# Attention outputs normalised head by head in their own layout, with the sums of weights carried by transfers

**Trace summary.** How to read it: one execution, slowest core, us unless ns; L and a number is a source line. 1 busy time by engine, 2 the same in 40 slices (tenths; PEclk the granted TensorE clock), 3 DMA queues, 4 the chain that set the end, 5 groups by cost and what they waited for, 6 DMA issues and landing times. The chain is left out here.

```text
span 1062.2 us, 29481 instructions
## 1 busy us (share of the span) xinstructions
PE 1002.8 (94%) x10088; PEld 821.1 (77%) x10088; DVE 867.6 (82%) x1979; ACT 750.1 (71%) x1839; POOL 188.4 (18%) x324
## 2 busy tenths in 40 slices
PE   3799999999999999999999999689999999999997
PEld 2577777777777777777777777368888888888886
DVE  6788888888888888888888886268888888888886
ACT  2277777777777777777777877357777777777775
POOL 4232232232231241241242121100000000000000
PEclk8599999999999999999999999779999999999999
DMA  2312322322322322322322221101111111111111
GB/s 51 95 50 78 89 57 75 89 60 73 91 59 75 90 60 73 89 62 73 86 63 75 79 68 32 36 5 48 48 50 48 46 47 49 50 48 46 47 50 40
DMA packets 115000, 65.03 MB, mean 61 GB/s; under 512 B 74632, under 2 KB 113808, under 8 KB 114860
## 3 DMA queue, kind: packets, MB, share of 16 engines
q1 hardware_dynamic: 114140, 62.94, 21.9%
q10 hardware_dynamic: 720, 0.20, 0.1%
HBM read 15.36 MB, written 16.38 MB: 30 GB/s over the span
## 5 line engine op out<-in xcount | busy, mean ns | idle before, releaser
L745 DVE TENSOR_REDUCE mx<-ps_s 125x2 f32<-125x500 f32 x512 | 333.1, 672 | 85.4 <-PE ps_s L911 83.4
L571 ACT ACTIVATE pt<-ps_st 125x500 f32<-125x500 f32 x512 | 296.7, 596 | 91.7 <-PE ps_st L938 89.7
L1146 ACT ACTIVATE hid<-ps_h,b_sel 128x250 f32<-128x250 f32 x512 | 198.1, 470 | 60.8 <-PE ps_h L1286 60.4
L936 PE MATMUL ps_st<-stacks 100*125 100x250 bf16 x1024 | 233.5, 280 | 1.0 <-ACT pt L571 0.3
L911 PE MATMUL ps_s<-stacks 96*125 96x250 bf16 x1024 | 201.0, 279 | 11.8 <-DVE mx L745 10.2
L938 PE MATMUL ps_st<-bf_consts 125*125 125x125 bf16 x1024 | 198.6, 220 | 0.0
L1286 PE MATMUL ps_h<-xt_all,ws 128*128 128x250 bf16 x1536 | 186.8, 271 | 0.0
L1296 PE MATMUL ps_e<-hid_h,ws 128*128 128x250 bf16 x1024 | 185.2, 270 | 0.2 <-DVE hid_l L1219 0.2
L936 PEld LDWEIGHTS ps_st<-stacks 100*125 100x125 bf16 x1024 | 140.2, 137 | 29.3 <-ACT pt L571 21.3
L1286 PEld LDWEIGHTS ps_h<-xt_all,ws 128*128 x1536 | 149.8, 98 | 16.0 <-issue 0.2
L1219 DVE TENSOR_TENSOR hid_l<-hid,hid_h 128x1000 bf16<-128x1000 f32 x128 | 153.7, 1201 | 4.5
(11 more groups left out here) (176 smaller groups left out, 1363.5 us busy)
## 6 DMA issues: line engine op xcount, KB each, us to landing
stacks<-parts SPq DMA_DIRECT2D x384, 62.5 KB, 2.6
h_rows<-h_all SPq DMA_DIRECT2D x64, 125.0 KB
h_ring<-h_rows SPq DMA_DIRECT2D x64, 125.0 KB
out_h<-out_sb SPq DMA_DIRECT2D x64, 125.0 KB
wf<-in_w SPq DMA_DIRECT2D x16, 256.0 KB, 3.4
xq_rows<-xq SPq DMA_DIRECT2D x48, 62.5 KB
xe_rows<-xe SPq DMA_DIRECT2D x48, 62.5 KB, 2.4
x_raw<-in_x SPq DMA_DIRECT2D x16, 125.0 KB, 3.6
```

The costliest lines, as they stand in the source:

```text
L571: act.activation(pt[0:P, h, :, :].rearrange("p a t -> p (a t)"), ps_st[h % 2][0:P, 0:NT * T], ACT.Exp, scale=LAMBDA).then_inc(s_exp, 1)
L745: dve.tensor_reduce(mx[0:P, h * NT:(h + 1) * NT], ps_s[h % 2][0:P, 0:NT * T].rearrange("p (a t) -> p a t", a=NT), AX_X, ALU.max).then_inc( ...
L936: pe.matmul(dst, head(1, row, h, ROWS_ALL, t * P, P), head(0, row, h, ROWS_ALL, 0, T), start=True, stop=True)
L1146: last = act.activation(hid[:, k, c, :], ps_h[2 * k + half][:, j * T:(j + 1) * T], ACT.Gelu, bias=b1_sel[:, c, k, b:b + 1])
```

**Timings so far.**

| what | before |
|---|---|
| median time | 1064.22 us |
| the profiled execution's own time | 1064.38 us |
| its span | 1062.2 us |
| TensorE matmuls busy | 1002.8 us, 94% |
| VectorE busy | 867.6 us, 82% |
| ScalarE busy | 750.1 us, 71% |
| GpSimd busy | 188.4 us, 18% |
| 352 to 436 us of the span (84 us, attention): PE, DVE, ACT, POOL busy | 81.92, 72.28, 64.23, 25.61 us |
| first and last start of the turn to tokens (256 instructions, 4 a row) | 60.5 and 673.2 us |
| 300 to 468 us: what the issue of `stack` waited for ScalarE's copy of the query and key parts | 46.9 us in 14 waits |
| one set of five `xq_rows` issues (every fourth row) | 438.21 to 442.00 us |

**Computes.**

```python
def _L0_attn_ref(x, w_qkv, w_out, b_out):
    ...
    attn = jnp.einsum('bhqd,bhkd->bhqk', q, k) / math.sqrt(hd)
    ...
    attn = jax.nn.softmax(attn + bias[None, None, :, :], axis=-1)
    out = jnp.einsum('bhqk,bhkd->bqhd', attn, v).reshape(batch, seq_len, hidden)
    return jnp.einsum('bsh,oh->bso', out, w_out) + b_out
```

**Modification.**

- `weigh`'s output is copied to `o_sb` as before, now with two buffers. Its rows of sums (4 rows of 500) go by a transfer to 80 rows of 25 (`weight_sums`), VectorE takes their reciprocals, a second transfer writes these to DRAM (`recip_out`), and a third reads them back, each head's to its 32 rows (`recip_rows`).
- GpSimd multiplies `o_sb` by them (`o_normed`, 128 rows of 500).
- Both turns, ScalarE's copy of the turned output and VectorE's product are gone. `project` takes two products a half in place of one, with w_out laid out in two parts with rows of zeros.
- Projection, the second norm and the router of a row come one iteration later, and the pipeline has one iteration more.
- In SyncE's order `recip_rows` stands ahead of `stack`, `weight_sums` behind it, `recip_out` behind `max_rows`, then `spill`.

```diff
-    for i in range(-3, B + 2):
+    for i in range(-3, B + 3):
...
+            def weight_sums(row):
+                sp.wait_ge(s_oev, row.count(2))
+                if row.after(1):
+                    sp.wait_ge(s_rec, row.plus(-1).count())
+                sp.dma_start(o_den[:], o_sb[HD:D:CG, row.u % 2, :, :].rearrange(
+                    "p g (c t) -> p (g c) t", t=CHUNK)).then_inc(s_den, 16)
+
+            def recip_out(row):
+                sp.wait_ge(s_rec, row.count())
+                sp.dma_start(recips[row.u % 2].rearrange("(n t) -> n t", t=CHUNK), o_rec[:]).then_inc(s_rd, 16)
+
+            def recip_rows(row):
+                sp.wait_ge(s_rd, row.count(16))
+                if row.after(1):
+                    sp.wait_ge(s_on, row.plus(-1).count())
+                sp.dma_start(o_wide[:].rearrange("p g t -> p (g t)"),
+                             recips[row.u % 2].rearrange("(j o n) -> j o n", j=HG, o=1).broadcast_to(
+                                 [HG, CG, 2 * T])).then_inc(s_wide, 16)
...
             def iteration(i):
-                here, new, nxt, done = (i.plus(k) for k in (5, 3, 1, -2))
+                here, new, nxt, old, last = (i.plus(k) for k in (5, 3, 1, -1, -2))
+                if last.exists:
+                    recip_rows(last)
                 if new.exists:
                     stack(new)
+                if old.exists:
+                    weight_sums(old)
                 if nxt.exists:
                     max_rows(nxt)
+                if old.exists:
+                    recip_out(old)
+                if last.exists:
+                    spill(last)
                 if begins_group(here) and here.group > 0:
                     normed_rows(here.group)
-                if done.exists:
-                    spill(done)
...
+            def o_normed(row):
+                pool.wait_ge(s_wide, row.count(16))
+                if row.after(1):
+                    pool.wait_ge(s_prj, row.plus(-1).count())
+                pool.tensor_tensor(ot[:], o_sb[:, row.u % 2, :, :], o_wide[:], ALU.mult).then_inc(s_on, 1)
...
-            def o_turned_out(row):
-                act.wait_ge(s_ot, row.count())
-                if row.after(1):
-                    act.wait_ge(s_prj, row.plus(-1).count())
-                act.copy(ot[:], ps_tail[:, 0:T]).then_inc(s_otb, 1)
...
-            def o_normed(row):
-                dve.wait_ge(s_oq, row.count())
-                o = ps_tail[0:P, :].rearrange("p (t h d) -> p t h d", t=NT, h=NH)
-                dve.reciprocal(o_rec[0:P, :, :], o[:, :, :, HD]).then_inc(s_rec, 1)
-                dve.wait_ge(s_rec, row.count())
-                rec = o_rec[0:P, :, :].rearrange("p t (h o) -> p t h o", o=1).broadcast_to([P, NT, NH, HD])
-                dve.tensor_tensor(o_n[0:P, :, :, :], o[:, :, :, 0:HD], rec, ALU.mult).then_inc(s_on, 1)
+            def recip(row):
+                dve.wait_ge(s_den, row.count(16))
+                if row.after(1):
+                    dve.wait_ge(s_wide, row.plus(-1).count(16))
+                dve.reciprocal(o_rec[:], o_den[:]).then_inc(s_rec, 1)
...
+                    if h == 5 and old.exists:
+                        recip(old)
...
-            def turn_to_tokens(row):
...
-                for t in range(NT):
-                    for g in range(2):
-                        last = pe.transpose(ps_tail[0:P, (2 * t + g) * D:(2 * t + g + 1) * D],
-                                            o_sb[:, g, t * P:(t + 1) * P], identf[:])
-                last.then_inc(s_oq, 1)
-
-            def turn_o(row):
-                pe.wait_ge(s_on, row.count())
-                turn(ps_tail, lambda t: o_n[0:P, t, :, :].rearrange("p h d -> p (h d)")).then_inc(s_ot, 1)
-
             def project(row):
-                pe.wait_ge(s_otb, row.count())
+                pe.wait_ge(s_on, row.count())
+                if row.after(1):
+                    pe.wait_ge(s_h2, row.plus(-1).count())
...
-                    dst = ps_tail[0:P, t * D:(t + 1) * D]
-                    pe.matmul(dst, ot[:, t * P:(t + 1) * P], w_out[:], start=True, stop=False)
+                    dst = ps_tail[0:P, (NT + t) * D:(NT + t + 1) * D]
+                    for g in range(2):
+                        pe.matmul(dst, ot[:, g, t * P:(t + 1) * P], w_out[:, g, :], start=(g == 0), stop=False)
...
-                    if h == 4 and old.exists:
-                        turn_to_tokens(old)
+                    if h == 5 and last.exists:
+                        project(last)
```

More of the change, by code:

```diff
@@ L38 @@
 H_RING = 4
+CHUNK = 25
+NC = T // CHUNK
 PIECE = 2 * D
@@ L149, in begins_group, with attention_phase @@
     return row.exists and row.u % U == 0
-def attention_phase(nc, h_rows, ws, fills, biases, xt_all, sg_all, identf, attn_b_col, gate_b_row, consts, consts16,
+def attention_phase(nc, h_rows, recips, ws, fills, biases, xt_all, sg_all, identf, attn_b_col, gate_b_row, consts, consts16,
                     stack_rows, ones_rows, x, W_ve,
@@ L201, in attention_phase @@
         w_in = sb("w_in", [D, 4, D], BF16)
-        w_out = sb("w_out", [D, D])
+        w_out = sb("w_out", [D, 2, D])
         wrf = sb("wrf", [D, 1 + E])
@@ L220, in attention_phase @@
         pt = sb("pt", [D, NH, NT, T])
[L221 to L224, removed]
+        o_sb = sb("o_sb", [D, 2, 2, T])
+        o_den, o_rec = sb("o_den", [NH * NC, CHUNK]), sb("o_rec", [NH * NC, CHUNK])
+        o_wide = sb("o_wide", [D, 2, T])
+        ot = sb("ot", [D, 2, T])
         spare = xt_all[:, B - 8:B, :, :].rearrange("p b a t -> p (b a t)").bitcast(F32)
@@ L283, in attention_phase @@
             "exp_done", "pv_product"))
-        (s_oev, s_oq, s_rec, s_on, s_ot, s_otb, s_prj, s_h2, s_st2, s_ag2, s_ve2, s_rp2, s_rs2, s_xn2,
+        (s_oev, s_den, s_rec, s_rd, s_wide, s_on, s_prj, s_h2, s_st2, s_ag2, s_ve2, s_rp2, s_rs2, s_xn2,
          s_x2t, s_x2h, s_x2l, s_sg, s_sgo) = (sem(n) for n in (
-            "o_out", "o_by_token", "recip", "o_normed", "o_turned", "o_turned_out", "o_projected",
+            "o_out", "weight_sums_in_rows", "recip", "recip_in_dram", "recip_in_place", "o_normed", "o_projected",
             "h2_made", "stats2", "aggr2", "var2", "power2", "rstd2", "norm2", "norm2_turned",
@@ L382, in _ @@
             next_x(1)
-            sp.dma_start(w_out[:], w_out_T).then_inc(s_wo, 16)
+            sp.dma_start(w_out[:].rearrange("p g d -> p (g d)"), w_out_T).then_inc(s_wo, 16)
             sp.dma_start(wrf[:, 0:1], attn_w).then_inc(s_wo, 16)
@@ L484, in iteration @@
             def iteration(i):
[L485 to L488, removed]
+                scan, ahead, here, last, done = (i.plus(k) for k in (7, 6, 5, -2, -3))
                 if begins_group(scan) and scan.group > 0:
@@ L492, in iteration @@
                     deviation(done)
+                if last.exists:
+                    o_normed(last)
                 if begins_group(ahead) and ahead.group > 0:
                     deviation_of_inputs(ahead.group)
+                if begins_group(here) and here.group > 0:
+                    normed_low(here.group)
+                    parts_of_x(here.group)
                 if begins_group(scan) and scan.group > 0:
@@ L553, in h2_out @@
                     act.wait_ge(s_spill[row.u], 16 * (row.first // L))
-                act.copy(h_all[0:P, row.u, :], ps_tail[0:P, 0:NT * D]).then_inc(s_h2, 1)
+                act.copy(h_all[0:P, row.u, :], ps_tail[0:P, NT * D:2 * NT * D]).then_inc(s_h2, 1)
             def qk_hi(row):
@@ L581, in o_out @@
                 act.wait_ge(s_pvp, row.count(2, g + 1))
-                if row.after(1):
-                    act.wait_ge(s_oq, row.plus(-1).count())
-                act.copy(o_sb[:, g, :], ps_o[:, 0:T]).then_inc(s_oev, 1)
-            def o_turned_out(row):
-                act.wait_ge(s_ot, row.count())
-                if row.after(1):
-                    act.wait_ge(s_prj, row.plus(-1).count())
-                act.copy(ot[:], ps_tail[:, 0:T]).then_inc(s_otb, 1)
+                if row.after(2):
+                    act.wait_ge(s_on, row.plus(-2).count())
+                act.copy(o_sb[:, row.u % 2, g, :], ps_o[:, 0:T]).then_inc(s_oev, 1)
             def norm2_hi(row):
@@ L596, in iteration @@
             def iteration(i):
-                ahead, new, nxt, old, done = (i.plus(k) for k in (6, 3, 1, -1, -2))
+                ahead, new, nxt, old, last, done = (i.plus(k) for k in (6, 3, 1, -1, -2, -3))
                 for h in range(NH):
@@ L612, in iteration @@
                         norm2_hi(done)
+                    if h == 6 and last.exists:
+                        h2_out(last)
                     if h == 4 and begins_group(ahead) and ahead.group > 0:
                         rstd_wide(ahead.group)
-                    if h == 5 and old.exists:
-                        o_turned_out(old)
                     if h == 5 and i.exists:
@@ L620, in iteration @@
                         normed_high(ahead.group)
```

(67 more changed lines are left out.)

**Predicted.** SyncE's serial loop was to bound the attention phase: 9.7 us, with group issues 10.3 to 10.7 us a row, 35 to 60 us more; leaning low, plus a few us of drain, gave 1095 us, range 1042 to 1135 us.

**After the run.** Slower: a run takes 28.9% more time than it did.

| | before | after |
|---|---|---|
| median time | 1063.68 us (1062.81 to 1064.5, 4 runs) | 1371.28 us (1366.88 to 1373.6, 4 runs) |
| ratio, 95% interval | | 1.2886 (1.2868 to 1.2903) |
| span of the profiled execution | 1062.2 us | 1367.0 us |
| us a row in the attention phase | 9.73 | 14.36 |
| PE, DVE, ACT, POOL busy, 300 to 468 us | 163.47, 143.69, 127.66, 51.43 us | 132.45, 90.27, 84.45, 49.62 us |

What follows compares the result with a forecast made beforehand.

Steps and rivals of the forecast that it cites:

- the change takes 0.27 us a row from it: Attention phase, TensorE: two turns gone (0.60 and 0.38 us), projection's float32 products doubled (0.71 us more); some 17 us over 64 rows.
- a new loop through SyncE: Attention phase: sums land, reciprocal, write lands, read issued, stack issued; 9.7 us without gaps against a plain row's 9.3 us.
- the six stack transfers: SyncE's queue: the next row's stack, issued behind the read-back and ahead of the next sums, counted as 2.63 and 1.24 us.
- the 2.2 us assumed: SyncE's loop: landing of the reciprocals' write to DRAM, an estimate somewhat under the 2.6 us landing.
- counted in the sum: SyncE's loop: 2.6 (sums land), 0.35 (reciprocal), 2.2 (write lands), 0.65 (read issued), 2.63 and 1.24 (stack): 9.7 us.
- some 2.6 us after its issue: SyncE's transfers: time from issue to landing, used in the loop for the landing of the sums.
- 10.3 to 10.7 us a row, 35 to 60 us: Attention phase: row time once group issues (2.19 us or more, two of four rows) join SyncE's loop, and the phase's loss.
- The way to the other side: SyncE's loop shorter than a row, slack takes group rows, engines' savings count in full: about 1040 us; faster given chance 0.27.

**Why the forecast of 1095 us was wrong.**

**The cause of the loss.** The kernel became 308 us slower, and the main cause is the transfer that reads the reciprocals back from DRAM: it is laid out as 4 groups by 32 repeats and takes 7.5 us to land (median of 64 rows). With 128 rows as its leading dimension and nothing else changed, it landed in 3.2 us and the kernel took 1137.03 us in place of 1371.28; with the leading 4 kept and other bytes read it stayed at 1386.06 us. So changing the pattern of this one transfer takes back 234 of the 308 us. It costs so much because it stands in a serial loop: read back, multiply, project, copy, issue the store of h, and only then issue the next read-back, 14.37 us in one turn of the trace. With the store issued one iteration later the kernel took 1278.67 us, with both mended 1109.35 us. The two gains, 234 and 93 us, overlap: together they are 262 us.

The Trainium skill, page "DMA: Bandwidth & Descriptors", section "Why a DMA increments its semaphore by 16 and not by 1", states that a transfer is shared among the largest number of engines, up to 16, that divides the slowest dimension of both of its patterns, and which engines: "on HWDGE the lowest-numbered k of the core's 16" (HWDGE is the path of SyncE's transfers). By that rule 128 rows fed from a pattern of 4 run on 4 engines, and the traces agree: the read-back's semaphore has four late increments a transfer with a leading 4 (6.5 to 7.5 us after the issue) and sixteen with a leading 128, and the landing is 7.5 us with a leading 4, 4.5 us with half the bytes, 3.2 us with a leading 128. Which four engines they are the traces don't show. By the same rule the transfer of the sums (4 source rows to 80) would share those lowest four engines and wait there behind the read-back. The traces fit: this transfer has five increments in every run, as the slow read-back has, and lands in a median of 4.6 us behind the slow read-back and of 2.0 us once that was spread, and VectorE's waiting for it fell from 208 us to 94.3 us.

**Step by step.**
- TensorE has the most work, and the change takes 0.27 us a row from it: the work was judged rightly in its instructions (two turns gone, the projection's doubled), and it was worth nothing, as TensorE then stood idle, 184 us of it ahead of the projection alone.
- "Against that stands a new loop through SyncE, which works in order": right in kind, and the direction was right. Of its members the six stack transfers took 2.6 and 1.2 us to issue, as forecast, where nothing was backed up, and the write to DRAM landed in 1.4 us, less than the 2.2 us assumed.
- The read of the reciprocals was counted in the sum by its issue alone, 0.65 us: this is the step that failed. Its landing was put at nothing, and what stands behind it (the product, the projection, the copy and the store of h, for all of which the next read-back waits) was left out of the loop. The landing that the prediction went by, "some 2.6 us after its issue", had been read from the stack's transfers, which move 62.5 KB each; the read-back is of 250 KB with a leading 4 and landed in 7.5 us. The loop that closed was this other one: in one turn of it the trace has 7.90 us to the landing and 6.47 us more to the next read-back's issue.
- The store's place in that loop is a fault also with a fast read-back: moving it was worth 93 us with the landing at 7.5 us and still 28 us with the landing at 3.2 us.
- "10.3 to 10.7 us a row, 35 to 60 us": with the read-back spread a row took 10.77 us and the kernel 1137.03 us, 72 us above before. That the sum comes near this is in part luck: it had no wait for the store, and its landings of the sums and of the write (2.6 and 2.2 us) were in fact 2.0 and 1.4 us.
- The way to the other side, about 1040 us if the small transfers land in about 1.8 us: the write did land in 1.4 us, and even with both faults mended the kernel stayed at 1109.35 us.

**The clock fell with the waiting.** TensorE's granted clock was 1.00 from 300 to 468 us before and 0.80 after, a mixture of its two levels, as stretches of the kernel after show (PE, PEld, DVE, ACT, POOL busy, granted clock, DMA share, GB/s):

```profile
394.00:397.00 3.00, 3.00 (x37) 2.07 (x36) 2.37 (x4) 2.88 (x8) 0.38 (x2) 1.00 0.25 70
...
400.00:403.00 3.00, 0.00 (x0) 0.00 (x0) 0.00 (x0) 0.00 (x0) 0.13 (x1) 0.56 0.36 81
...
408.50:413.50 5.00, 5.00 (x37) 3.27 (x35) 3.77 (x13) 2.09 (x4) 0.89 (x2) 0.50 0.28 82
414.50:419.50 5.00, 5.00 (x55) 3.86 (x53) 4.75 (x11) 3.96 (x11) 2.37 (x4) 1.00 0.29 72
```

TensorE was busy at 2.4 GHz, then idle for 6.62 us until 404.16, waiting for GpSimd's product; the clock fell within that time, stood at 1.2 GHz in the third of these rows and was back at 2.4 GHz in the last. Sixteen products of weights and values took 1.87 us at 411.71 and 1.04 us at 415.99. From 300 to 600 us TensorE waited up to 7.3 us at a time for GpSimd's product, and over the whole run the score products rose from a mean of 279 to 312 ns. TensorE's busy time rose from 9.5 to 11.3 us a row, although the change had taken work from it. With the read-back spread the clock was 0.98 again (300 to 468 us). So the low clock came with the waiting and went with it; how many of the 308 us are its own no run separates.

**What to carry to other kernels.**

Before a broadcast or any transfer is put on a path that repeats, look at its outermost dimension on both sides: 4 in front made 250 KB land in 7.5 us, 128 in front in 3.2 us, and the time of issue (0.58 and 0.48 us) hardly tells them apart. Where the data itself forces the 4, cut the transfer by group: four transfers of 32 rows, with the right factors, made the kernel 190 us faster than the change (1180.83 us), still 117 us above the kernel before; this together with the later store was not run. Don't price a transfer by the median of another one of a different shape. And list for each in-order queue what every issue waits for: a store that waits for this row's result, placed ahead of the next row's first load, makes a pipeline serial, and the latency in it then counts in every row.

**What was not expected of the hardware.**

A transfer with a leading 4 delays those behind it: the stack's transfers, unchanged, landed in 3.4 us in place of 2.6 us (2.7 us with 128 rows in front of the read-back), and the sums in 4.6 us in place of 2.0 us. A write of 7.8 KB to DRAM landed in 1.4 us. And reading one piece of DRAM 32 times over was no slower than reading distinct rows in the same pattern: a landing of 7.5 us against 8.1 us, and 1371.28 us against 1386.06 us for the kernels.
